# Slot rows gathered by index instead of scattered, five shared down tiles before the slots and four behind, final sums on TensorE

### What is the reference?

```python
h = patches(x) @ Wp.T + tok_b + pos            # [8, 64, 256]
h = concat([h, txt], axis=1)                   # [8, 141, 256]: 1128 tokens
h = h + attention(layernorm(h))                # linear attention, 16 heads
# in it: z = 1 / (q . k.sum(-1) * SCALE + 256);  out = ((q k^T) v * SCALE + v) * z, gated, projected
xf = layernorm(h).reshape(1128, 256)
router = xf @ Wg                               # 8 experts
top_logits, idx = top_k(router, 2); probs = softmax(top_logits)
y  = sum over the 2 chosen e: prob_e * ((silu(xf @ W1[e]) * (xf @ W2[e])) @ W3[e])   # hidden width 352
y += (silu(xf @ Ws1) * (xf @ Ws2)) @ Ws3       # shared expert, width 704
return h + y
```

### What was edited?

- Attention: ahead of the Gram matmuls the diagonal and the constant (C - 1) are written to PSUM by matmuls; a matmul with ones on the left gives the sums on every row, so the `spread` matmuls, the addition of the identity and the small reciprocal go, and a 256-wide reciprocal comes. The mixing matmuls go ahead of the turn and the projection of the pair before.
- The first three w12 high parts move ahead of the ups; GpSimd's three low parts start when the last normed tile is there.
- The scatter to the slots, the fill with empty rows and the loads of slots go. The normed rows are written twice to `xn_dram`; VectorE finds each pair's slot and row (`reach`, `inside`, `what`, `pick`), 18 matmuls (`select`) sum up for each slot row the source row and the gate; GpSimd gathers each slot's rows by that index, up to four ahead.
- Five instead of seven shared down tiles run before the slots, four behind; a `spin` of 14 matmuls goes. The last expert's low parts are made within the first two slots.
- At the end both rows of a token are summed by two matmuls with the identity into PSUM, and VectorE adds the sum to the tile.

```diff
-        DOWN = (6, 7, 4, 5)
-        BEFORE_SLOTS = 7
+        DOWN = (6, 7, 4, 5, 6, 4, 5, 6, 7)
+        SUM = (0, 1, 2)
+        BEFORE_SLOTS = 5
...
 # GpSimd
-            pool.dma_start(slot_dram.rearrange("(s p) c -> p s c", p=P),
-                           empty[:, :].unsqueeze(1).broadcast_to([P, SLOTS, ROW])).then_inc(slot_zero, 16)
...
+            pool.wait_ge(n2, TF)
             for e in POOL12:
                 low(w12, w12l, w12h, e, e)
-            pool.wait_ge(slot_zero, 16)
-            pool.wait_ge(rt_pos, 1)
-            for i in range(TF):
-                n = rows_of(i)
-                for j in range(2):
-                    pool.indirect_dma_start(
-                        out=slot_dram, out_offset=bass.IndirectOffsetOnAxis(ap=posu[0:n, j, i:i + 1], axis=0),
-                        in_=xn2[0:n, i, :], in_offset=None).then_inc(slot_out, 16)
+            def gather(s):
+                if s >= 2:
+                    pool.wait_ge(sl_tx, s - 1)
+                pool.indirect_dma_start(
+                    out=sl_x[:, s % 2, :], out_offset=None, in_=xn_dram,
+                    in_offset=bass.IndirectOffsetOnAxis(ap=idx[:, s:s + 1], axis=0),
+                    bounds_check=2 * T - 1, oob_is_err=False).then_inc(sl_ld[s % 2], 16)
+            pool.wait_ge(xn_out, 16 * 6)
+            pool.wait_ge(rt_idx, 1)
+            for s in range(4):
+                gather(s)
             for s in range(SLOTS):
+                if s + 4 < SLOTS:
+                    gather(s + 4)
                 pool.wait_ge(sl_yr, s + 1)
...
 # VectorE, attention
-                dve.tensor_tensor(mm2[:, j, :], ps[:, j, 0:C], blocks[...], ALU.mult).then_inc(at_m, 1)
-                dve.tensor_tensor(mm2[:, j, :], mm2[:, j, :], ident2[...], ALU.add).then_inc(at_m2, 1)
+                dve.tensor_tensor(mm3[:, j, :], ps[:, j, 0:C], blocks[...], ALU.mult).then_inc(at_m, 1)
+            def inverse(b):
+                j = b % 2
+                dve.wait_ge(at_z, b + 1)
+                dve.reciprocal(zr[:, j, :], ps[:, j, C:2 * C]).then_inc(at_r, 1)
...
 # VectorE, routing
+            then(dve.tensor_tensor(reach[:, :, :], each(at_pos, SLOTS + 1),
+                                   slot_at[:, :].unsqueeze(1).broadcast_to([P, 2 * TF, SLOTS + 1]), ALU.is_ge))
+            then(dve.tensor_reduce(slot1[:, :], reach[:, :, :], AX_X, ALU.add))
+            then(dve.scalar_tensor_tensor(out=row_of[:, :], in0=slot1[:, :], scalar=-float(P), in1=at_pos, op0=ALU.mult, op1=ALU.add))
+            shared_h(KS + 8)
+            then(dve.tensor_tensor(inside[:, :, :], reach[:, :, 0:SLOTS], reach[:, :, 1:SLOTS + 1], ALU.subtract))
+            dve.tensor_tensor(what[:, :, 0, :], inside[:, :, :], each(row_y..., SLOTS), ALU.mult).then_inc(rt_pick, 1)
+            dve.tensor_tensor(what[:, :, 1, :], inside[:, :, :], each(odds..., SLOTS), ALU.mult).then_inc(rt_pick, 1)
+            def pick_rows(k):
+                dve.tensor_scalar(pick[:, k, :], row_no[:, :], row_of[:, k:k + 1], None, ALU.is_equal).then_inc(rt_pick, 1)
+            dve.wait_ge(xn_out, 16 * 6)
+            for k in range(4):
+                pick_rows(k)
+            shared_h(KS + 9)
...
+            dve.wait_ge(rt_sum, 2 * TF)
+            then(dve.tensor_scalar(fetched[:, :], ps[:, 4, SUMS:SUMS + SLOTS], NOBODY, None, ALU.add))
+            dve.tensor_copy(idx[:, :], fetched[:, :]).then_inc(rt_idx, 1)
+            dve.tensor_copy(gate[:, :], ps[:, 4, SUMS + SLOTS:SUMS + 2 * SLOTS]).then_inc(rt_gate, 1)
...
-            lows = [(low12, e) for e in range(E) if e not in POOL12] + [(low3, e) for e in range(E)]
+            lows = [(low12, e) for e in range(E - 1) if e not in POOL12] + [(low3, e) for e in range(E - 1)]
...
             h_prod(0, 0)
-            with dve.Fori(0, SLOTS // 2 - 1) as i:
+            low12(E - 1)
+            dve_body(0, 0)
+            low3(E - 1)
+            dve_body(1, 1)
+            with dve.Fori(1, SLOTS // 2 - 1) as i:
...
+            def combine(i):
                 n = rows_of(i)
-                dve.tensor_tensor(hb[0:n, i, :], hb[0:n, i, :], yb[0:n, i, k * C:(k + 1) * C], ALU.add).then_inc((y_a, o_r)[k], 1)
+                dve.wait_ge(s_o, i + 1)
+                dve.wait_ge(y_p2, i + 1)
+                dve.tensor_tensor(hb[0:n, i, :], ps[0:n, SUM[i % 3], 0:C], hb[0:n, i, :], ALU.add).then_inc(o_r, 1)
...
 # TensorE
+                for b in (2 * gp, 2 * gp + 1):
+                    pe.matmul(ps[:, b % 2, 0:C], ident[:, :], diag, start=True, stop=False, skip_group_check=True)
+                    pe.matmul(ps[:, b % 2, C:2 * C], many[:, :], diag, start=False, stop=False, skip_group_check=True)
...
+                pe.matmul(ps[:, b % 2, C:2 * C], ones[:, :], mm3[:, b % 2, :], start=False, stop=True,
+                          skip_group_check=True).then_inc(at_z, 1)
...
+            def select(k):
+                pe.wait_ge(rt_pick, 2 + k + 1)
+                n = rows_of(k % TF)
+                pe.matmul(ps[:, 4, SUMS:SUMS + 2 * SLOTS], pick[0:n, k, :],
+                          what[0:n, k, :, :].rearrange("p v s -> p (v s)"),
+                          start=(k == 0), stop=(k == 2 * TF - 1), skip_group_check=True).then_inc(rt_sum, 1)
...
-            for i in range(BEFORE_SLOTS):
+            for i in range(BEFORE_SLOTS - 1):
                 shared_down(i)
-            spin(14, 3)
             x_turn(0, 0, 0)
+            shared_down(BEFORE_SLOTS - 1)
...
+            def pair_sum(i):
+                n = rows_of(i)
+                pe.wait_ge(ld_y[i], 16)
+                if i >= 3:
+                    pe.wait_ge(o_r, i - 2)
+                for k in range(2):
+                    ins = pe.matmul(ps[0:n, SUM[i % 3], 0:C], ident[0:n, 0:n], yb[0:n, i, k * C:(k + 1) * C], start=(k == 0), stop=(k == 1))
+                ins.then_inc(y_p2, 1)
+            for i in range(TF):
+                pair_sum(i)
```

More of the change, by code:

```diff
@@ L50 @@
 SLOTS = (2 * T + E * (P - 1)) // P
-ROW = C + 4
 NOBODY = 4096.0
@@ L138, in fused_layer @@
         assert over[0] >= a0 + E * KH * C * 4
-        xn2 = place("xn2", [P, TF, ROW], where=over)
+        at_xn2 = [over[0], over[0] + TF * C * 4]
+        xn2 = place("xn2", [P, TF, C], where=over)
+        pick = nc.alloc_sbuf_tensor_at("pick", [P, 2 * TF, P], F32, offset=at_xn2[0])
+        sl_xTh = place("sl_xTh", [P, 2, C], F32R, where=at_xn2)
+        sl_xTl = place("sl_xTl", [P, 2, C], F32R, where=at_xn2)
+        sl_y = place("sl_y", [P, 2, C], where=at_xn2)
+        sl_s = place("sl_s", [P, 2, H], where=at_xn2)
         m1 = place("m1", [P, TF], where=over)
@@ L151, in fused_layer @@
         base = place("base", [P, E], where=over)
+        what = place("what", [P, 2 * TF, 2, SLOTS], where=over)
         g0 = at[0]
@@ L195, in fused_layer @@
         qkb = place("qkb", [P, 2 * C])
+        many = nc.alloc_sbuf_tensor_at("many", [P, P], F32, offset=at[0])
         posb = place("posb", [P, C])
+        cmps = nc.alloc_sbuf_tensor_at("cmps", [P, SLOTS, E], F32, offset=at[0])
         tokb = place("tokb", [P, C])
@@ L201, in fused_layer @@
         assert hs0 + KS * SW * 4 <= w0
[L202 to L206, removed]
+        over = [hs0, hs0 + KS * SW * 4]
         sl_h = place("sl_h", [P, 2, H], where=over)
@@ L209, in fused_layer @@
         sl_hTl = place("sl_hTl", [P, 2, KH * P], F32R, where=over)
-        sl_y = place("sl_y", [P, 2, C], where=over)
         sl_x = place("sl_x", [P, 2, C])
@@ L219, in fused_layer @@
         ident2 = place("ident2", [P, KC, P])
[L220 to L227, removed]
         gb = place("gb", [P, C])
         pb = place("pb", [P, C])
+        after = [at_blocks, at[0]]
+        reach = place("reach", [P, 2 * TF, SLOTS + 1], where=after)
+        inside = place("inside", [P, 2 * TF, SLOTS], where=after)
+        posf = place("posf", [P, 2, TF], where=after)
+        adr = place("adr", [P, TF, E], where=after)
         cb = place("cb", [P, 3, KC])
         eps = place("eps", [P, 1])
-        empty = place("empty", [P, ROW])
         st = place("st", [P, TA, 6])
@@ L240, in fused_layer @@
         slot_no = place("slot_no", [P, SLOTS])
-        tok_no = place("tok_no", [P, TF])
-        tail = place("tail", [P, SLOTS, ROW - C])
-        twice = place("twice", [P, SLOTS])
+        row_y = place("row_y", [P, 2, TF])
+        row_no = place("row_no", [P, P])
+        slot_at = place("slot_at", [P, SLOTS + 1])
+        fetched = place("fetched", [P, SLOTS])
+        odds = place("odds", [P, 2, TF])
+        slot1 = place("slot1", [P, 2 * TF])
+        row_of = place("row_of", [P, 2 * TF])
         gate = place("gate", [P, SLOTS])
         idx = place("idx", [P, SLOTS], U32)
-        posu = place("posu", [P, 2, TF], U32)
+        prd = place("prd", [P, 2, TF, E])
+        upto = place("upto", [P, E])
         esl = place("esl", [P, SLOTS])
@@ L258, in fused_layer @@
         ld_hb = sem("ld_hb")
-        ld_tail = sem("ld_tail")
-        h_out, slot_zero = sem("h_out"), sem("slot_zero")
```

(165 more changed lines are left out.)

58 lines of the change are left out of this document (14 added, 44 removed).

### Where does the old version spend its time?

The page is one execution under the profiler, slowest core; times in us unless marked ns, Lnnn a source line. Parts: engine busy times, 40 slices in busy tenths (PEclk is TensorE's granted clock), DMA queues, the critical chain, the costliest instruction groups (busy, mean ns, idle before and its releaser), DMA issues.

```text
span 312.5 us, 5530 instructions
## 1 busy us (share of the span) xinstructions
PE 275.5 (88%) x1785; PEld 252.4 (81%) x1786; DVE 163.1 (52%) x385; ACT 129.3 (41%) x241; POOL 81.1 (26%) x98
## 2 busy tenths in 40 slices
PE   2869899999988977899799999889999999999940
PEld 2768789898877866799699876689999999999820
DVE  0047785666767446953646298344333333443236
ACT  2124465579363106345524491034444444444300
POOL 9603000370002000004702788203222222322210
PEclk9979999999999779999979999999999999999995
DMA  6986219959614545920000312512222222220057
GB/s 184 203 202 221 53 37 340 395 220 318 144 37 64 194 72 98 287 72 0 2 0 15 109 68 86 76 45 73 80 71 66 62 67 62 67 74 14 0 168 276
DMA packets 46263, 36.09 MB, mean 115 GB/s; under 512 B 24707, under 2 KB 41828, under 8 KB 46229
## 3 DMA queue, kind: packets, MB, share of 16 engines
q1 hardware_dynamic: 41900, 24.45, 28.5%
q0 software_dynamic: 3280, 8.78, 8.7%
q10 hardware_dynamic: 1064, 2.62, 2.7%
HBM read 25.02 MB, written 12.42 MB: 120 GB/s over the span
## 4 chain that ended last, share of the span: by engine, by line
PE 59%; DMA 10%; DVE 9%; SPq 7%; POOL 7%; issue 5%; ACT 2%; POOLq 0%; DVEq 0%; ACTq 0%
PE ps L1573 15%; PE ps L1591 9%; PE ps L1485 8%; POOL slot_dram L597 7%; PE ps L1321 7%; SPq L438 4%; PE ps L1330 4%; PE ps L1581 3%; DMA wnat<-in_L_attn_p_w_dram 3%; DMA mix_dram<-ogr 2%; PE ps L1423 2%; PE ps L1286 2%; DVE hb L1207 2%; PE ps L1537 2%; DMA xs<-mix_dram 1%
## 5 line engine op out<-in xcount | busy, mean ns | idle before, releaser
L605 POOL DMA_INDIRECT y_dram<-sl_y,idx x25 | 24.6, 985 | 76.3 <-ACT sl_y L797 76.3
L1573 PE MATMUL ps<-w12h,sl_xTh 128*128 x100 | 34.3, 343 | 0.4 <-DVE sl_xTl L1148 0.4
L1181 DVE TENSOR_TENSOR sl_hTl<-ps,sl_hTh 128x384 fp32r<-128x384 f32 x25 | 14.0, 558 | 37.8 <-ACT sl_hTh L791 37.8
L1573 PE MATMUL ps<-w12l,sl_xTh 128*128 x100 | 32.2, 322 | 0.0
L1573 PE MATMUL ps<-w12h,sl_xTl 128*128 x100 | 32.1, 321 | 0.0
L797 ACT ACTIVATE sl_y<-ps,gate 128x256 f32<-128x256 f32 x25 | 11.8, 474 | 42.1 <-PE ps L1591 42.1
L597 POOL DMA_INDIRECT slot_dram<-xn,posu x18 | 22.4, 1245 | 20.6 <-DVE posu L1136 15.5
L1485 PE MATMUL ps<-x2Th,ws12h 128*128 128x384 f32 (+1 forms) x72 | 25.0, 347 | 2.5 <-DVE hsT L1052 2.3
L1556 PE MATMUL ps<-ws,hsT 128*128 128x256 f32 (+3 forms) x108 | 26.9, 394 | 0.0
L1556 PEld LDWEIGHTS ps<-ws,hsT 128*128 128x128 f32 (+3 forms) x108 | 18.8, 187 | 7.3 <-issue 5.3
L1485 PE MATMUL ps<-x2Th,ws12l 128*128 128x384 f32 (+1 forms) x72 | 24.4, 338 | 0.0
(11 more groups left out here) (235 smaller groups left out, 696.8 us busy)
## 6 DMA issues: line engine op xcount, KB each, us to landing
w<-in_L_ffn_W_dram SPq DMA_DIRECT2D x16, 352.0 KB, 8.2
slot_dram<-empty POOLq DMA_DIRECT2D x1, 3250.0 KB, 13.0
sl_x<-slot_dram SPq DMA_DIRECT2D x25, 128.0 KB, 2.1
w<-in_L_ffn_W_dram SPq DMA_DIRECT2D x8, 256.0 KB, 4.1
ws<-in_L_ffn_Ws_dram SPq DMA_DIRECT2D x2, 704.0 KB, 5.1
hb<-h_dram SPq DMA_DIRECT2D x1, 1024.0 KB
mix_dram<-og SPq DMA_DIRECT2D x8, 128.0 KB
xs<-mix_dram SPq DMA_DIRECT2D x8, 128.0 KB, 2.0
```

The source lines that it names most:

```text
L605: pool.indirect_dma_start(out=y_dram, out_offset=bass.IndirectOffsetOnAxis(ap=idx[:, s:s + 1], axis=0), in_=sl_y[:, s % 2, :], in_offset=N ...
L1181: dve.tensor_tensor(sl_hTl[:, j, :], ps[:, 4 * j + 2, 0:KH * P], sl_hTh[:, j, :], ALU.subtract).then_inc(sl_hl, 1)
L1573: ins = pe.matmul(ps[:, 4 * j + n, 0:H], x[:, j, k * P:(k + 1) * P], w[:, at12], start=(k == 0 and w is w12hf and x is sl_xTh), stop=(k == ...
```

### How long did it take before?

| what | value |
|---|---|
| median of 3 runs | 311.56 us (311.17 to 316.54) |
| the profiled execution: its own time, its span | 314.29 us, 312.5 us |
| TensorE busy | 275.5 us, 88% |
| VectorE, ScalarE, GpSimd busy | 163.1, 129.3, 81.1 us |
| chain that ended last: TensorE, DMA, VectorE, GpSimd | 59%, 10%, 9%, 7% |
| stretch 72 to 110 us: TensorE busy, granted clock | 34.15 of 38 us, 0.96 |
| the `spread` matmuls of the last pair, at 113.09 us | 2.08 us |
| 110 to 131 us | 15.94 of 21 us, 0.92 |
| 131 to 156 us | 22.96 of 25 us, 1.00 |
| 156 to 170 us | 13.72 of 14 us, 0.88 |
| 170 to 206 us (GpSimd's scatter: 22.25 us) | 33.85 of 36 us, 1.00 |
| 206 to 294 us (the slots) | 87.16 of 88 us, 1.00 |
| 294 to 312.5 us (the end) | 6.56 of 18.5 us, 0.77 |

### Faster or slower?

The edit cost 3.5% of the run time.

The changed kernel takes 323.19 us, median of 4 runs (322.4 to 328.58), against 314.05 us for the kernel before timed beside it: the ratio is 1.035, 95% interval 1.0287 to 1.0414. It is slower, by 3.5%. Some executions fall in a slower state of the chip, as the one of 328.58 us; the medians are over all runs, the ratio over the fast ones alone. Its profiled execution took 323.1 us, with a span of 321.4 us against 312.5 us.

What follows compares the result with a forecast made beforehand. TensorE was taken to bound the kernel from the attention to the last slot. Sum: 311.6 us, less 12.5 for the earlier first slot, plus 1 for the loop's start and 5.5 for the end, gives 305.6 us, range 301.5 to 309.5.

Steps and rivals of the forecast that it cites:

- the attention: Attention: spreading matmuls and two VectorE steps go, four 256-column matmuls per pair come back; 1.5 us gained.
- the routing: Routing's first comparison: GpSimd's low parts move to before the logits are ready and no longer run beside it; 4 us gained.
- the start of the slots: First slot: starts near 190.5 us, 12.5 us earlier with the first two gains; the loop's start costs 1 us more.
- the end: After the last slot: down tiles about 10.4 us, pair sums 9 us, one more addition; 5.5 us lost.
- The selecting: End of routing: 18 small matmuls after VectorE's new comparisons, estimated at 2.5 us.
- The first slot after the first down tile: Before the slots: scatter no longer holds them; five 2.98 us tiles end together with VectorE's work, about 15.5 us.
- The slots: Slot loop: unchanged at 3.5 us a slot, its start costs 1 us more.
- The way that the forecast named to a slower kernel: TensorE waits for routing, its clock falls, five down tiles take twice 2.98 us: 318 us; chance of slower 0.04.

### Why was the prediction wrong?

The forecast was 305.6 us, a gain of 6 us, with a chance of 0.04 for slower; measured was a loss of 3.5%, 323.19 us, with 8.9 us between the two profiled spans. The forecast held that TensorE sets the pace from the attention to the last slot, and summed four terms: the attention, the routing, the start of the slots, the end.

**The attention, forecast 1.5 us shorter, became 9.8 us longer: this is the step that failed.** The forecast counted what went (matmuls of 2.08 us in the last pair, two steps of VectorE) and the four matmuls that came. The new 256-wide reciprocal on VectorE, which the change brings in the place of a narrow one, stands nowhere in its sum. It takes 1.75 us, twice in each of four pairs, and TensorE and the next pair's projections wait behind it: in this stretch VectorE, not TensorE, set the pace. With the reciprocal replaced by a product of the same operand (0.42 us), and nothing else changed, the kernel took 313.19 us instead of 323.19 us. That is the main cause of the outcome: these 10.0 us are more than the 9.1 us by which the changed kernel lay above the kernel before, and the ratio to the kernel before fell from 1.035 to 0.997. Two kernels timed together, both without the added matmuls and one without the division too, took 322.2 and 309.87 us: 12.3 us for the division. With that product in its place the stretch was 57.72 us against 58.96 us before, 1.2 us shorter, near the 1.5 us that the forecast gave. That the rest of the term came out so near is in part luck: the 2.08 us it started from belong to the last pair, at a granted clock of 0.58 (113 to 117 us); in the other three pairs the same matmuls took 1.16, 1.06 and 1.81 us.

The price could be estimated from the trace of the kernel before (shortest, median and longest time of one, in ns):

```profile
L1114 DVE TENSOR_SCALAR exs<-ex x1: 167/167/167, 158.1 to 158.1; 128x9 f32<-128x9 f32 x1
L1115 DVE RECIPROCAL xn<-exs x1: 216/216/216, 158.3 to 158.3; 128x9 f32<-128x9 f32 x1
L941 DVE RECIPROCAL zr<-zs x4: 178/178/178, 77.8 to 112.9; 128x4 f32<-128x4 f32 x4
```

A reciprocal of 128x9 took 216 ns, and a `TENSOR_SCALAR` of 128x9 beside it 167 ns: 49 ns more for 9 columns, 5.4 ns a column. For 256 columns that is an estimate of 1.4 us on top of the 0.42 us of an ordinary step, 1.8 us in all. The slope between the two reciprocals, 7.6 ns a column, gives an estimate of 2.1 us. 1.75 us came. The Trainium skill says in the page "Vector Engine (DVE) Microarchitecture Reference", section 3.2, that the reciprocal is an iterated divide chain over all eight slices which takes up the whole pipeline. The runs here show its time, 1.75 us against 0.42 us, and not how it is made.

**The added matmuls, the nearest other suspect, cost a few us at most.** With the four per pair left out and the reciprocals kept, the kernel took 322.2 us: 1.0 us less by the medians, 4.4 us by the ratios to the kernel before (1.0211 against 1.035, with overlapping intervals). With the division left out as well it took 309.87 us, 3.3 us less than without the division alone. In the profile of the first of these two the stretch was no shorter, with waits and a lower granted clock (0.83 against 0.93) where the matmuls had been; how much of their cost the reciprocals hide stays open.

**Routing freed of GpSimd: right in kind.** The first comparison fell from 2.13 to 0.23 us, TensorE's wait behind it from 2.32 to 0.43 us, and the granted clock, 0.88 from 156 to 170 us before, is 1.00 from the first up to the slots. The forecast had this, from GpSimd's low parts of weights no longer running beside the comparison, and gave it 4 us. The whole stretch of ups and routing is 1.04 us longer; it now holds the 18 selecting matmuls, whose step in the chain of waits is 3.95 us, so that about 2.9 us were freed. The selecting was put at 2.5 us, an estimate without a row behind it, and 1.5 us too little. The Trainium skill, in the page "GPSIMD Engine Reference", section 1, says that GpSimd shares its SBUF interfaces with VectorE and contends with VectorE instructions of two SBUF inputs. The comparison is one, and both traces agree: 2.13 us while GpSimd worked, 0.23 us when it did not.

**The first slot after the first down tile: right.** With the scatter gone and five down tiles ahead of the slots instead of seven, 26.37 us became 17.27 us, 9.1 us less; the forecast's numbers imply 9.5 us (12.5 less 1.5 and 4, plus 2.5 for the selecting). The forecast had TensorE's tiles and VectorE's low parts end at the same moment; VectorE ended last, and TensorE stood 2.15 us for it.

**The slots and the end: right.** The slots took 0.65 us more (1 forecast). The end took 4.77 us more (5.5 forecast): 10.56 us of down tiles, put at 10.4, and 8.04 us of pair sums, put at 9, all on TensorE. The way that the forecast named to a slower kernel, TensorE at its lower clock level in the down tiles, did not come: four tiles took 11.96 us at a granted clock of 1.00. In three of the four edited kernels the clock did fall one step later, at the first slot behind its wait of 2.16 us, and the slots took 1.3 to 2.4 us longer there.

With the attention alone put back as it was, the kernel took 314.01 us against 314.15 us before. The other gains (9.1 us at the first slot, about 2.9 us in the routing) were mostly taken up by the selecting (4 us) and the longer end (4.8 us); in the two profiled executions the stretch from the first up to the end is 181.5 us before and 178.9 us after, and the times show no difference beyond their interval of about half a per cent.

### What carries over to other kernels?

When a narrow step is widened to save a spread or a turn, price every operation at its new width, by the slope between two widths or two operations in the trace at hand; one that is cheap at 9 columns can cost four times an ordinary one at 256. Taking out a second, smaller suspect while the first still sets the pace may say little: here it gave 1.0 or 4.4 us, by the way of reckoning, and 3.3 us, by medians and ratios alike, once the first was gone. Time the changed kernel again beside its edited versions, or go by the ratios. Work moved behind a loop is paid at the end, less what a transfer there already hides: here 5.96 us more of down tiles moved the start of the final sums by 3.4 us, since before the change the additions waited for the rows until 7.1 us after the same point.

### What did the runs show of the hardware that was not expected?

VectorE's reciprocal of 128x256 float32 took 1.75 us in each of eight cases, the product with a constant in its place 0.42 us, the product of two operands 0.42 us. At 9 columns the difference between reciprocal and `TENSOR_SCALAR` was only 0.05 us.

In one profile, leaving out matmuls made the stretch they stood in no shorter: TensorE stood 2.13 us in the place of four of them, and its granted clock over the stretch was 0.83 against 0.93 with them (1.00 is 2.4 GHz, the lower level 1.2 GHz). The timeline shows the eight Gram matmuls behind that wait at 2.05 us, with a granted clock of 0.50, where in the changed kernel, behind the added matmuls, the same eight took 1.16 us. Such a wait does not always bring this: with the division left out too, TensorE stood 1.94 us at the same place, the clock stayed at 1.00, and the eight took 1.13 us.
